# First attention's queries and keys made on TensorE inside the recurrence, stored, and read per tile by the attention

**Trace summary.** One profiled execution on the slowest core, in us unless ns is written; L12 is line 12 of the kernel. 1 busy time (PEld: TensorE's weight loads), 2 busy tenths in 40 slices (PEclk: granted clock), 3 DMA queues, 4 the chain that ended last, 5 costly groups with the idle time before them and its releaser, 6 DMA issues. The chain is left out here.

```text
span 6101.5 us, 79079 instructions
## 1 busy us (share of the span) xinstructions
PE 5186.8 (85%) x25900; PEld 3059.0 (50%) x25900; DVE 4328.9 (71%) x8814; ACT 2801.8 (46%) x5994; POOL 3318.3 (54%) x1922
## 2 busy tenths in 40 slices
PE   6667767777656999999899899999989989996877
PEld 2222222222214666666555466666655555554755
DVE  5999999999996777777433377777753336662348
ACT  5666766666663555555211255555531113331233
POOL 5999989989984444444111244444421117775424
PEclk8888888888877999999999999999999999998988
DMA  5555545555541111111112111111111134444755
GB/s 131 124 122 127 140 116 132 127 127 130 125 104 52 41 44 45 44 41 47 56 52 60 50 32 36 32 36 32 36 51 52 52 102 154 135 130 113 205 187 184
DMA packets 502556, 550.10 MB, mean 90 GB/s; under 512 B 73121, under 2 KB 402805, under 8 KB 498052
## 3 DMA queue, kind: packets, MB, share of 16 engines
q1 hardware_dynamic: 465348, 523.66, 31.8%
q10 hardware_dynamic: 9152, 19.19, 0.9%
q0 software_dynamic: 27648, 2.19, 0.4%
HBM read 395.86 MB, written 218.35 MB: 101 GB/s over the span
## 5 line engine op out<-in xcount | busy, mean ns | idle before, releaser
L607 POOL TENSOR_TENSOR db<-durep,brep 128x2048 f32<-128x2048 f32 x256 | 1160.8, 4535 | 166.5 <-DVE p_h L514 155.7
L1096 POOL TENSOR_TENSOR rn<-n,mhalf 128x16 f32<-128x16 f32 x128 | 374.8, 2928 | 1080.6 <-DVE n L1054 1080.6
L466 ACT ACTIVATE p_h<-dlrep,am 128x512 f32<-128x512 f32 x1024 | 704.2, 691 | 210.6 <-DVE hh L525 178.6
L321 PE MATMUL p_acc<-hh,fold 128*32 128x512 f32 x2048 | 347.3, 757 | 514.4 <-DVE hh L525 513.8
L514 DVE TENSOR_TENSOR_SCAN p_h<-p_h,hlast,db 128x512 f32<-128x512 f32 x576 | 716.8, 1274 | 0.0
L938 ACT ACTIVATE probT<-p_t 128x512 f32<-128x512 f32 x256 | 152.8, 597 | 819.9 <-PE p_t L855 819.9
L525 DVE TENSOR_TENSOR hh<-p_h,crep 128x512 f32<-128x512 f32 x768 | 513.8, 669 | 0.0
L800 PE MATMUL p_qk<-wqkv,hT 128*128 128x512 f32 x1024 | 488.4, 600 | 2.5 <-DVE rot_sin L1048 1.6
L1855 POOL DMA_INDIRECT dispatched<-xe,idx x384 | 395.3, 1029 | 130.7 <-issue 113.8
L1390 POOL TENSOR_TENSOR grstd<-grstd,mhalf 128x4 f32<-128x4 f32 x32 | 32.6, 1018 | 793.2 <-DVE grstd L1317 793.2
L868 PE MATMUL p_o<-probT,v 128*64 128x128 f32 x4096 | 407.4, 280 | 12.4 <-DVE probT L1031 7.3
(11 more groups left out here) (257 smaller groups left out, 11821.5 us busy)
## 6 DMA issues: line engine op xcount, KB each, us to landing
dlrep<-delta_rows SPq DMA_DIRECT2D x256, 256.0 KB
durep<-drive_rows SPq DMA_DIRECT2D x256, 256.0 KB
ew<-in_L_ffn_w SPq DMA_DIRECT2D x192, 176.0 KB
brep<-bc_rows SPq DMA_DIRECT2D x64, 256.0 KB
crep<-bc_rows SPq DMA_DIRECT2D x64, 256.0 KB
delta_rows<-dl SPq DMA_DIRECT2D x64, 256.0 KB
drive_rows<-du SPq DMA_DIRECT2D x64, 256.0 KB
hx<-stream SPq DMA_DIRECT2D x256, 64.0 KB, 2.0
```

Source lines behind the costliest of these rows:

```text
L321: ins = pe.matmul(p_acc[32 * j:32 * j + 32, :], fold[:], hh[s % 2][:, j], start=False, stop=(g == NG - 1), skip_group_check=True)
L466: act.activation(p_h[:, (i % BANKS) * CH:(i % BANKS + 1) * CH], dlrep[use % 2][:, j], ACT.Exp, scale=am[:, q, j, g:g + 1]).then_inc(s_ex, 1)
L607: pool.tensor_tensor(out=db[s % 2][:], in0=durep[use % 2][:], in1=brep[c % 2][:, g:g + 1, :].to_broadcast([P, 4, CH]), op=ALU.mult).then_i ...
L1096: pool.tensor_tensor(out=rn[k][:], in0=n2[k][:], in1=mhalf[:], op=ALU.pow).then_inc(s_rn, 1)
```

**Timings so far.**

- time, median of 3: 6094.55 us (6093.37 to 6095.41)
- profiled execution, its own time / span: 6103.23 us / 6101.5 us
- busy share of the span: PE 85%, DVE 71%, POOL 54%, ACT 46%
- granted TensorE clock, mean: 0.926 of full speed
- DMA: 550.10 MB, mean 90 GB/s

**Reference program.**

```python
xn = _layernorm(x)
s = mamba(xn)                      # in_proj, conv, x_proj, dt_proj, scan, out_proj
g = silu(two_layers(xn))           # the attention below is in each layer
x = x + s * g

def shift_token(t):                # second half of the features comes from the token before
    t1, t2 = split(t, 2); t2 = pad(t2)[:, :-1]
    return concatenate([t1, t2])

def _layer(x, wqkv, qs, ksc, wo, ...):
    h = shift_token(x)
    q, k, v = split(h @ wqkv, 3)   # 8 heads of 64, INNER = 512
    q, k = l2norm(q) * qs, l2norm(k) * ksc
    q, k = rotary_xpos(q, k)
    o = local_attention(q, k, v)   # windows of 128 tokens, each sees itself and the one before
    x = x + o @ wo
    ...                            # gated feed-forward
```

**Patch.** For layer 0 alone, the query and key projection of each tile leaves `attention` and goes into the chunk loop of `mamba`: eight times per chunk TensorE multiplies the transposed, normalised input (now with one column ahead, for the token shift) by `w_qk`, ScalarE copies the bank to `qs`, and a DMA stores it to `qk_d`. `attention` of layer 0 loads each tile's queries and keys to `qk`, and ScalarE copies them to the PSUM tile `p_qk` that the squares and the rotation read as before. To make room, `ee` shares the buffer of `du`, `so` holds two tiles and is stored twice per chunk, and the PSUM banks of dt_proj, in_z and out_proj are dealt out anew. In `attention` of layer 0 the orders also change: TensorE does the values where the queries were and splits the output projection around `turn_prob`; VectorE takes both maxima ahead of the first normalisation and copies the first transposed probabilities ahead of the residual; ScalarE does the squares ahead of the second half's exponentials. Layer 1 keeps its order.

```diff
+    w_qk = sb("w_qk", [P, DH, 2 * INNER])
+    qs = [sb(f"qs{k}", [P, INNER]) for k in range(2)]
+
+    xT = sb("mxT", [P, DH, 1 + CH])
     xr = sb("xr", [P, Q, WC - 1 + CH])
     xd = sb("xd", [R + 2 * NST, CH])
-    ee, dl, du = (sb(n, [P, Q, CH]) for n in ("ee", "dl", "du"))
+    dl, du = (sb(n, [P, Q, CH]) for n in ("dl", "du"))
+    ee = du
...
-    so = sb("so", [P, CT, D])
+    so = sb("so", [P, 2, D])
...
+            def queries_keys(f, i):
+
+                j, n = i // 2, i % 2
+                if i == 0 and f == 0:
+                    pe.wait_ge(s_wqk, 16)
+                elif i == 3:
+                    pe.wait_ge(s_rl, 4 * f + 4)
+                elif i == 4:
+                    pe.wait_ge(s_qe, 8 * f + 3)
+                elif i == 6 and f > 1:
+                    pe.wait_ge(s_so, 3 * (f - 2) + 3)
+                elif i == 6:
+                    pe.wait_ge(s_qe, 8 * f + 5)
+                elif i > 0:
+                    pe.wait_ge(s_qe, 8 * f + (i if i != 5 else 4))
+                k = 0 if i in (3, 5) else 1
+                pe.matmul(p_f[k][:], xT[:, 0, 1 + j * P:1 + (j + 1) * P], w_qk[:, 0, n * INNER:(n + 1) * INNER], start=True,
+                          stop=False)
+                pe.matmul(p_f[k][:], xT[:, 1, j * P:(j + 1) * P], w_qk[:, 1, n * INNER:(n + 1) * INNER], start=False,
+                          stop=True).then_inc(s_qk, 1)
...
+                part = max(j - 1, 0)
                 if j == 0:
                     pe.wait_ge(s_yz, 4 * e + 4)
-                if j % 2 == 0:
                     if e + 2 < NC:
-                        pe.wait_ge(s_rl, 4 * (e + 2) + 2 + half)
+                        pe.wait_ge(s_rl, 4 * (e + 2) + 3)
                     elif e + 2 == NC:
-                        pe.wait_ge(s_zr, 4 * (NC - 1) + 2 + half)
+                        pe.wait_ge(s_zr, 4 * (NC - 1) + 3)
                     else:
-                        pe.wait_ge(s_so, 2 * e)
+                        pe.wait_ge(s_so, 3 * (e - 1) + 2)
+                elif j == 2:
+                    pe.wait_ge(s_so, 3 * e + 1)
+                elif j == 3:
+                    if e + 2 < NC:
+                        pe.wait_ge(s_qe, 8 * (e + 2) + 5)
+                    elif e + 2 == NC:
+                        pe.wait_ge(s_qe, 8 * NC)
+                    else:
+                        pe.wait_ge(s_so, 3 * e)
+                o = D if j == 1 else 0
                 for q in range(Q):
-                    ins = pe.matmul(p_f[2 - 2 * half][:, (j % 2) * D:(j % 2 + 1) * D],
-                                    sz[e % 2][:, q, j * P:(j + 1) * P], w_out[:, q, :], start=(q == 0), stop=(q == Q - 1))
-                ins.then_inc(s_op, 1)
+                    ins = pe.matmul(p_f[(2, 2, 1)[part]][:, o:o + D], sz[e % 2][:, q, j * P:(j + 1) * P], w_out[:, q, :],
+                                    start=(q == 0), stop=(q == Q - 1))
+                if j > 0:
+                    ins.then_inc(s_op, 1)
...
-                elif n == 5:
+                elif n == 5 and here:
                     x_proj(f)
-                elif n in (6, 7):
+                    queries_keys(f, 0)
+                elif n in (6, 7) and here:
                     dt_proj(f, 2 * n - 12)
                     dt_proj(f, 2 * n - 11)
-                elif n in (11, 12):
-                    in_z(f, n - 11)
-                elif n == 13:
+                    queries_keys(f, n - 5)
+                elif n in (8, 9, 10, 11):
+                    if c > 0:
+                        out_proj(c - 1, n - 8)
+                    if here and n < 11:
+                        queries_keys(f, n - 5)
+                    elif here:
+                        in_z(f, 0)
+                elif n == 12 and here:
+                    in_z(f, 1)
+                    queries_keys(f, 6)
+                elif n == 13 and here:
                     in_z(f, 2)
                     in_z(f, 3)
                 elif n == 14:
-                    turn(f)
-                elif n == 15:
+                    if 0 < f <= NC:
+                        queries_keys(f - 1, 7)
+                    if here:
+                        turn(f)
+                elif n == 15 and here:
                     in_x(f, 0)
                     in_x(f, 1)
...
             def turn(f):
                 if f > 0:
                     act.wait_ge(s_inz, 4 * f)
+                    act.wait_ge(s_qk, 8 * f)
+                    act.wait_ge(s_xT, f)
+                if f % CPB == 0:
+                    act.wait_ge(s_one, 1)
+                    act.activation(xT[:, 1, 0:1], one[:], ACT.Copy, scale=0.0).then_inc(s_ahead, 1)
+                else:
+                    act.activation(xT[:, 1, 0:1], xT[:, 1, CH:CH + 1], ACT.Copy).then_inc(s_ahead, 1)
+                act.wait_ge(s_ahead, f + 1)
                 act.wait_ge(s_tr, f + 1)
-                act.activation(xT[:, 0], p_f[2][:], ACT.Copy)
-                act.activation(xT[:, 1], p_f[0][:], ACT.Copy).then_inc(s_xT, 1)
+                act.activation(xT[:, 0, 1:], p_f[2][:], ACT.Copy)
+                act.activation(xT[:, 1, 1:], p_f[0][:], ACT.Copy).then_inc(s_xT, 1)
+
+            def queries_keys(f, i):
+                if 8 * f + i > 1:
+                    act.wait_ge(s_qst[i % 2], 16 * (4 * f + i // 2))
+                act.wait_ge(s_qk, 8 * f + i + 1)
+                act.activation(qs[i % 2][:], p_f[0 if i in (3, 5) else 1][:], ACT.Copy).then_inc(s_qe, 1)
...
             def front(c, n):
                 if n in (3, 5) and c >= -1:
                     silus(c, (n - 3) // 2)
-                if n in (10, 12) and c > 0:
-                    out_proj(c - 1, (n - 10) // 2)
+                if n in (10, 11, 12) and c > 0:
+                    out_proj(c - 1, n - 10)
                 if n == 13 and c + 2 < NC:
                     norm(c + 2)
                 f = c + 2 if n > 14 else c + 1
+                if n == 15 and 0 < f <= NC:
+                    queries_keys(f - 1, 7)
                 if f < 0 or f >= NC:
                     return
                 if n in (0, 1):
@@ -426,18 +495,27 @@
                     in_x(f, 2 * n + 1)
                 elif n == 6:
                     x_proj(f)
+                    queries_keys(f, 0)
                 elif n == 7:
                     dt_proj(f, 0)
                     dt_proj(f, 1)
+                    queries_keys(f, 1)
                 elif n == 8:
                     softplus(f, 0)
                     dt_proj(f, 2)
+                    queries_keys(f, 2)
                 elif n == 9:
                     dt_proj(f, 3)
+                    queries_keys(f, 3)
                 elif n == 10:
                     softplus(f, 1)
+                    queries_keys(f, 4)
+                elif n == 11:
+                    queries_keys(f, 5)
                 elif n in (12, 13):
                     in_z(f, n - 12)
+                    if n == 13:
+                        queries_keys(f, 6)
...
+            def store_out(e, half):
+                sp.wait_ge(s_so, 3 * e + 1 + 2 * half)
+                at = (e + 1) * CH + half * CH // 2
+                sp.dma_start(tiles(ssm_out[at:at + CH // 2, :]), so[:]).then_inc(s_st, 16)
+
+            def store_qk(f, i):
+                sp.wait_ge(s_qe, 8 * f + i + 1)
+                at = f * CH + i // 2 * P
+                sp.dma_start(qk_d[at:at + P, i % 2 * INNER:(i % 2 + 1) * INNER], qs[i % 2][:]).then_inc(s_qst[i % 2], 16)
...
+            sp.dma_start(w_qk[:], A["L0_ffn_wqkv"][0, :, 0:2 * INNER].rearrange("(c p) n -> p c n", p=P)).then_inc(s_wqk, 16)
             spread_bc(0)
+            for i in range(5):
+                store_qk(0, i)
             store_delta(0, 0)
             spread_delta(0, 0)
+            store_qk(0, 5)
+            store_qk(0, 6)
             store_xn(1)
+            store_qk(0, 7)
             for q in (1, 2, 3):
                 store_delta(0, q)
...
                 if c + 1 < NC:
                     spread_bc(c + 1)
+                    store_qk(c + 1, 0)
+                    store_qk(c + 1, 1)
                 spread_delta(c, 3)
                 if c + 1 < NC:
+                    store_qk(c + 1, 2)
+                    store_qk(c + 1, 3)
+                if c > 0:
+                    store_out(c - 1, 0)
+                if c + 1 < NC:
                     store_delta(c + 1, 0)
+                    store_qk(c + 1, 4)
+                    store_qk(c + 1, 5)
                     store_delta(c + 1, 1)
+                if c > 0:
+                    store_out(c - 1, 1)
+                if c + 1 < NC:
                     spread_delta(c + 1, 0)
+                    store_qk(c + 1, 6)
                     store_delta(c + 1, 2)
-                if c > 0:
-                    store_out(c - 1)
                 if c + 2 < NC:
                     store_xn(c + 2)
                 if c + 1 < NC:
+                    store_qk(c + 1, 7)
                     store_delta(c + 1, 3)
...
+    made = l == 0
```

(139 more changed lines are left out.)

13 lines of the change are left out of this document (4 added, 9 removed).

**Predicted.** The prediction took TensorE to bound the first attention, with VectorE's chain taking over after the change, and VectorE to pace the recurrence: 6094.6 - 86 (attention) + 24 (recurrence and opening) = 6032 us, range 5970 to 6082.

**Outcome.** The kernel now needs 0.56% more time.

The changed kernel takes 6129.24 us (median of 8, 6126.45 to 6132.47), the kernel before on the same chip 6095.29 us (median of 8). The ratio is 1.0056, with a 95% interval of 1.0045 to 1.0067: slower by 34 us. The forecast was 6032 us, faster.

The account below looks back on a forecast made before the run.

Parts of the forecast that it names:

- The path in the recurrence: Recurrence and opening: VectorE sets the pace, new matmuls and ScalarE copies mostly fit in slack; 24 us in all.
- the failed step: Recurrence: some steps start their decays later, about 1 us in each of 16 chunks.
- 256 matmuls at 0.69 us: Recurrence: the new query and key matmuls add 176 us of TensorE work.
- The other side: Recurrence steps 7 to 13: ScalarE and TensorE wait around shared banks, 112 us, about 6120 us; chance of slower 0.09.
- 86 us of gain in the attention: First attention: a tile falls from 16.04 to 14.7 us, 1.35 us less, over 64 tiles.
- The two waits: First attention, VectorE per tile: about 1.4 us for the second scores and 1.3 us for the transposes.
- a few tenths: First attention: taken off 12.7 + 2.7 us per tile, since fewer VectorE normalisations meet GpSimd's work.
- the 8 forecast: Opening: eight projections and evictions ahead of the first spread of the deltas cost perhaps 8 us.

Follow-up runs that it names:

- best-ordered run: Against the changed kernel, TensorE's multiplication and ScalarE's copy of each chunk's fourth query-key bank one step later; 6091.57 us, ratio 0.9992 to the kernel before.

**Why the prediction was wrong.**

**The main cause of the loss** is one cross-engine wait in the recurrence, and not the amount of work put there. In one chunk of the trace, at 739 us, TensorE reached the fourth query-key bank in its step 8 and stood 3.98 us for a copy that ScalarE makes in its step 9; from there it was late, and ScalarE, which takes the result in order ahead of the next decays, stood 3.93 us for it, and VectorE 2.85. With the multiplication and its copy one step later, and nothing else altered, the kernel took 6091.6 us where the changed kernel took 6129.2, and a chunk 113.9 us where it had taken 116.5: 2.5 us in each of 15 distances, 38 us. That is 38 of the 65 us that the chunks had lost. With the copy alone moved, TensorE still stood, and the time was 6136.0. The forecast was missed by more than this wait: with it gone the kernel is level with the one before (ratio 0.9992) and still 60 us above the 6032 forecast. By the profiled executions, of the 97 us by which the forecast was missed 49 lie in the chunks, 46 in the attention and 4 in the opening; the small rest goes the other way.

**The path in the recurrence: the failed step.** The prediction said that the new matmuls and copies mostly fit in slack, that some decays start about 1 us later in each of 16 chunks, and that the whole costs 24 us, 8 of them in the opening. The trace shows 65.0 us for the chunks and 12.2 for the opening, 77 in all. The failed step is the term of 1 us per chunk: it was 4.3 in each of the 15 distances between chunks. I had read that VectorE's first scans waited for decays only 40.5 us in 1500 and took the rest for slack of all engines. The slack was there, but it could not be had through this order of waits. The work was also put too low: the forecast counted 256 matmuls at 0.69 us, 176 us in all, but 0.69 us is the mean of one instruction of the trace, and each matmul of the program leaves two. The 512 were busy 285 us. The same work in the attention, two groups of 1.88 us per tile over 64 tiles, already gave 241. Behind the wait they run slow: a matmul took 2.07 us where it takes 1.02 at full clock.

**The other side was named and rated too low.** The strongest way in which the time could end slower was said to be ScalarE and TensorE waiting for each other around the shared banks, two steps of each chunk 3.5 us late, at about 6120 us, with a chance of 0.09 for slower. That was the mechanism; the waits of the changed kernel have it with 25.0 us on the one side and 40.4 on the other in 1200 us. That the 6120 lies near the measured 6129 is luck: its 112 us for the chunks were 65, and its 86 us of gain in the attention were about 40. The waits of the new `queries_keys` could be laid beside ScalarE's list before the run: the fourth bank waits for the fourth delta copy, which stands one step further down.

**The attention: direction and mechanism right, size half.** The prediction gave TensorE as the bound, and the tile falling from 16.04 to 14.7 us, where VectorE's chain takes over, 86 us off. The tile fell to 15.38, and from the first tile's store to the 63rd's that gave 40.3 us. TensorE is now busy 12.5 us of a tile and VectorE 12.4, and VectorE's chain with its waits fills the tile. The two waits were nearly as said, 1.37 and 1.32 us for 1.4 and 1.3. The term that was mis-sized is VectorE's work: 12.7 us of work and 2.7 of waits are 15.4, and to come to 14.7 the sum took off 0.7 us where the words had "a few tenths". The words were right: VectorE's work fell from 12.7 to 12.4 us. A third wait, 0.21 us for the output projection, was not in the sum, nor were idle times too short to be listed, 0.1 us in all. Putting back VectorE's old order left the tile at 15.49, in one execution: that reordering is worth about 0.1 us a tile. The rest came with the matmuls gone from TensorE and the new orders of TensorE and ScalarE, which no run separated.

**The opening: 12.2 us for the 8 forecast, by another mechanism in part.** The prediction had only the added projections and copies ahead of the first spread. Without the stores and the waits for them the opening was 7.5 us shorter, and 4.7 us of the 12.2 stayed. In the changed kernel ScalarE waited, with two buffers, 5.22 and 5.69 us for stores to land, and the queue, which takes its list in order, issued the first spread 12.5 us later than before, at 71.0 us. Spreading the first delta 11 us earlier, ahead of three of the stores, gave nothing, for then ScalarE's own list was the later one. The stores cost the chunks nothing: 116.5 us with them and without.

**What stays open.** A chunk of the best-ordered run still takes 1.8 us more than before (113.94 against 112.15). Moving one more multiplication and copy took a microsecond from one step and gave it to two others, so this looks like the work of the copies in ScalarE's list (0.59 us each, eight per chunk), but no run took that work away. Nor was the slow clock separated from the wait. In the chunk at 739 us the two matmuls of the late bank took 3.8 us from the start of the first to the end of the second where two take 1.9 at full clock, so by estimate half of ScalarE's 3.93 us is the clock's. Slow matmuls alone do not cost that much, though: in the repaired order those of the third bank took over 3 us in 13 of the 16 chunks, those of the fourth in 2 (9 and 12 in the changed kernel), and the chunk was 2.5 us shorter.

**What to carry to other kernels.**

When work is added to lists that several engines execute in order, lay every new wait beside the list of the engine that fulfils it: a wait for something that stands one step further down turns idle time into a stall, and it comes back through the next result that this engine owes. Busy shares don't show it; here TensorE's share of 300 to 1800 us was 78% in the slow order and 78% in the repaired one (1174.9 and 1170.2 us of 1500). And if moving the waiting end only moves the stall, look for the engine that stands first.

**What the runs showed of the hardware.**

TensorE's clock falls in such a wait: its mean is 0.92 from 735 to 739 us and 0.50 from 739 to 740. The windows of the changed kernel around it, with the clock as the first figure behind the busy times:

```profile
735.00:740.00 5.00, 1.02 (x2) 0.50 (x2) 5.00 (x7) 2.98 (x7) 5.00 (x2) 0.84 1.05 217
740.00:744.00 4.00, 4.00 (x6) 1.33 (x4) 1.61 (x2) 1.05 (x3) 4.00 (x3) 0.50 0.07 27
744.00:750.00 6.00, 6.00 (x29) 2.56 (x28) 5.54 (x6) 4.84 (x10) 4.50 (x3) 0.90 0.22 80
```

From 740 to 744 us TensorE is busy all the time at 0.50 of full clock, 1.2 GHz, right behind 3.98 us of standing; in the stretch behind it the mean is 0.90, most of it at the other level, 2.4 GHz. The Trainium skill, "TensorE: Matmul & The Clock Gate", Part 1, says that the throttled clock is the default and that activity releases it; the trace agrees, 0.50 behind the idle time and 0.90 behind the busy one. Over the whole stretch from 300 to 1800 us the clock rose with the added work, from 0.84 to 0.89, so the mean says the opposite of what happens in the step that costs.

The Trainium skill, "ScalarE: Activation LUTs", in the section on what a table load costs, gives 186 ns plus 0.833 ns per column for an activation with immediate scale and bias. By it the copy of 512 columns is an estimated 613 ns; the trace has 590, 4% less.
